# Layer kernel, batch 0: half 0 normalised ahead of half 1's statistics, transposes tile by tile, a weight load and the negations of the weights in other places

## The chip, the cores and the metric

One core of a Trainium2 chip. The metric is the device time of one execution in microseconds (us), taken as the median of several; lower is better. The profile comes from one more execution, recorded by the hardware profiler.

## What is computed

x has 4 batches of 512 tokens with 256 channels, all in float32. Cut to what matters:

```
xn = (x - mean(x)) / sqrt(var(x) + 1e-5)                   # per token
# recurrent part
i, f, g = xn @ Wi.T, xn @ Wf.T, xn @ Wg.T
gate = sigmoid(f);  v = silu(i) * (1 - gate)
o[t] = gate[t] * o[t-1] + v[t]                             # over the 512 tokens of a batch
o = o * rsqrt(mean(o*o) + 1e-5) * gnorm_w * g * sigmoid(g)
attn = o @ Wo.T
# feed-forward part
probs = softmax(xn @ w_router);  top 4 of 128 experts, weights renormalised
basis = silu(xn @ w_gate) * (xn @ w_up)                    # 8 groups of 128 channels
mixed = sum over the chosen experts and groups of (weight * mix) * basis
ffn = mixed @ w_down + (silu(xn @ s_gate) * (xn @ s_up)) @ s_down
out = x + attn + ffn
```

## The kernel before, in words

It is written for the five engines by hand: each has its own list of instructions in program order, and semaphores join them. Nothing schedules or reorders; what stands first in an engine's list runs first, and a waiting instruction holds all behind it on its engine.

Work goes batch by batch (b = 0 to 3). A batch is four tiles of 128 tokens (j); half h of a batch is tiles 2h and 2h + 1. Every float32 matrix product is made of three products of rounded parts: each operand is split into `hi` (rounded to fp32r) and `lo` (the rest), and the tensor engine adds hi*hi, lo*hi and hi*lo. For x this needs, per batch: statistics (`tile_stats`, `moments`), a power for 1/sqrt (gpsimd, L296 or L285), normalising (`half_norm` on the vector engine in batch 0, L505; gpsimd L288 in the others), transposes (tensor engine, L734), `high` (scalar engine), `low` (vector engine).

The recurrence weights `rec_w` (three matrices, w = 0, 1, 2) are loaded by the sync engine's queue and split by `rec_high` (scalar) and `rec_low` (vector). The routed weights `rou` (four pieces of 128x1024, 512 KB each) and `down` (640 KB) come through gpsimd's queue: a first transfer fills `rou_hi`, some engine writes its negative into `rou_lo` (`rou_negate`), and a second transfer that accumulates adds the original to it, so that `rou_lo` holds what the rounding lost (`rou_rest`, L303). `down` goes the same way (L437, L316). gpsimd issues these transfers in program order, between its own operations.

In a batch the tensor engine runs the recurrence products, the shared products (L719), the transpose of `chosen` (L806), the coefficient sums (L812), then the *units*: `unit(b, j, u)` makes `gate_ps[u]` and `up_ps[u]` for tile j in twelve products of 512 columns. The scalar engine takes silu of the gate (`act`, L405), the vector engine multiplies (`basis`, L576) and adds the four groups of a unit with their coefficients into `mixed` (L589 for the first, L592 for the rest; `mix(b, j, u)`). Ahead of the first transpose of `mixed` (L825) the tensor engine waits for `meansq` (L597), which stands on the vector engine behind `mix(b, 0, 0)` and `mix(b, 0, 1)`:

```
                unit(b, 1, 0)
                pe.wait_ge(meansq_ready, b + 1)
                mix_transpose(b, 0)
                unit(b, 1, 1)
```

gpsimd, after its transfers, does for each batch: `sumsq` (L319), the low parts of `gated` and of the shared part (L292, two each), the power on `meansq` (L327), and the normalising of the next batch.

Engines in the rows: PE is the tensor engine (PEld its weight loads), DVE the vector engine, ACT the scalar engine, POOL gpsimd, SP sync.

Of the kernel before, what the change touches and what calls it, by code (L numbers as in the profile page):

```python
# [22 lines left out]
def layer_kernel(nc, x, router_w, rec_w, shared_w, routed_w, down_w, gnorm, amps, escale, out):  # L23
    fp32 = mybir.dt.float32
    fp32r = mybir.dt.float32r
    ALU = mybir.AluOpType
    ACT = mybir.ActivationFunctionType
# [11 lines left out]
    NU = 2  # L39
# [10 lines left out]
    with ctx:  # L50
# [6 lines left out]
        def sem(name):  # L57
            return ctx.enter_context(nc.semaphore(name))
# [103 lines left out]
        shahi_ready = sem("shahi_ready")  # L162
        shalo_ready = sem("shalo_ready")
        rouneg_ready = sem("rouneg_ready")
        downneg_ready = sem("downneg_ready")
        mixw_steps = sem("mixw_steps")
        bn_ready = sem("bn_ready")
# [88 lines left out]
        @block.sync  # L256
        def _(sp):
            sp.dma_start(x_sb[0][:, 0:HT], x_v[0][:, 0:HT]).then_inc(x_half_loaded, 16)
            sp.dma_start(x_sb[0][:, HT:], x_v[0][:, HT:]).then_inc(x_loaded[0], 16)
            for w in range(3):  # L260
                sp.dma_start(rec_st[:, w], rec_w[w]).then_inc(rec_loaded[w], 16)
            sp.dma_start(sha_st[:], shared_w).then_inc(sha_loaded, 16)
            sp.dma_start(x_sb[1][:], x_v[1]).then_inc(x_loaded[1], 16)
            for b in range(NB):
                if 0 < b < LAST:
                    sp.wait_ge(gated_ready, b * DC + 1)
                    sp.dma_start(x_sb[(b + 1) % 2][:], x_v[b + 1]).then_inc(x_loaded[b + 1], 16)
                for j in range(NT):
                    sp.wait_ge(out_ready, b * NT + j + 1)
                    sp.dma_start(out_v[b, j], out_sb[j][:]).then_inc(out_stored[j], 16)  # L270
            for j in range(NT):
                sp.wait_ge(out_stored[j], 16 * NB)

        @block.gpsimd
        def _(pool):
# [27 lines left out]
                nc.gpsimd.dma_start(rou_lo[:, w], routed_w[w], accum_op=ALU.add).then_inc(roulo_loaded[w], 16)  # L303

            half_rstd(0)
            rou_round(0)
            rou_round(1)
            half_rstd(1)
            rou_round(2)
            rou_round(3)  # L310
            nc.gpsimd.dma_start(down_hi[:], down_w).then_inc(downhi_loaded, 16)
            for w in range(2 * NU):
                pool.wait_ge(rouneg_ready, w + 1)
                rou_rest(w)
            pool.wait_ge(downneg_ready, 1)
            nc.gpsimd.dma_start(down_lo[:], down_w, accum_op=ALU.add).then_inc(downlo_loaded, 16)  # L316
# [17 lines left out]
        def _(sc):  # L334
# [76 lines left out]
            for b in range(NB):  # L411
                if b == 0:
                    rec_high(0)
                    rec_high(1)
                    high(0, 0)
                    rec_high(2)
                    whole(0, 0)
                    high(0, 1)
                    sc.wait_ge(sha_loaded, 16)
                    nc.scalar.activation(sha_hi[:], sha_st[:], ACT.Copy).then_inc(shahi_ready, 1)  # L420
                    whole(0, 1)
                    rou_negate(0)
                    rou_negate(1)
                    take_logits(0)
                    for d in range(DC):
                        forget(0, d)
                    for j in range(NT):
                        exps(0, j)
                    rou_negate(2)
                    rou_negate(3)  # L430
                    for d in range(DC):
                        inputs(0, d)
                        outgate(0, d)
                    for d in range(DC):
                        shared_act(0, d)
                    sc.wait_ge(downhi_loaded, 16)
                    nc.scalar.activation(down_lo[:], down_hi[:].bitcast(fp32), ACT.Copy, scale=-1.0).then_inc(downneg_ready, 1)  # L437
                    take_chosenT(0)
                    for d in range(DC):
                        square(0, d)  # L440
                    for d in range(DC):
                        gated_high(0, d)
                else:
                    for d in range(DC):
                        for j in range(d * HT, (d + 1) * HT):
                            exps(b, j)
                        forget(b, d)
                    for d in range(DC):
                        inputs(b, d)
                        outgate(b, d)  # L450
                        square(b, d)
                    take_chosenT(b)
                    for d in range(DC):
                        gated_high(b, d)
                        shared_act(b, d)
                if b == 0:
                    unit_act(0, 0, 0)
                for d in range(DC):
                    shared_high(b, d)
                if b > 0:  # L460
                    unit_act(b, 0, 0)
                unit_act(b, 0, 1)
                unit_act(b, 1, 0)
                take_mixedT(b, 0)
                unit_act(b, 1, 1)
                unit_act(b, 2, 0)
                take_mixedT(b, 1)
                if b < LAST:
                    high(b + 1, 0)
                    high(b + 1, 1)  # L470
                unit_act(b, 2, 1)
                if b < LAST:
                    whole(b + 1, 0)
                    whole(b + 1, 1)
                unit_act(b, 3, 0)
                take_mixedT(b, 2)
                unit_act(b, 3, 1)
                if b < LAST:
                    take_mixedT(b, 3)
                    take_logits(b + 1)  # L480
                else:
                    take_mixedT(b, 3)

        @block.vector
        def _(dve):
# [27 lines left out]
            def rec_low(w):  # L513
                dve.wait_ge(rechi_ready, w + 1)
                nc.vector.tensor_tensor(rec_lo[:, w], rec_st[:, w], rec_hi[:, w].bitcast(fp32),
                                        ALU.subtract).then_inc(reclo_ready, 1)

            def find(b):
                wait_apart(dve, logits_ready, b + 1)
# [103 lines left out]
            dve.wait_ge(x_half_loaded, 16)  # L623
            tile_stats(0, slice(0, HT))
            moments(0, slice(0, HT))
            dve.wait_ge(x_loaded[0], 16)
            tile_stats(0, slice(HT, NT))
            half_norm(0)
            rec_low(0)
            moments(0, slice(HT, NT))  # L630
            low(0, 0)
            half_norm(1)
# [23 lines left out]
            for b in range(NB):  # L656
                for d in range(DC):
                    decays(b, d)
                if b == 0:
                    choose(0)  # L660
                    stats(1)
                    recur(0, 0)
                    recur(0, 1)
                    gate(0, 0)
# [14 lines left out]
                if 0 < b < LAST:  # L679
                    stats(b + 1)  # L680
                mix(b, 0, 0)
                mix(b, 0, 1)
                mean_square(b)
                mix(b, 1, 0)
# [30 lines left out]
        def _(pe):  # L715
# [11 lines left out]
                return last  # L727

            def transposes(b, h):
                pe.wait_ge(xn_ready, b * NT + (h + 1) * HT)  # L730
                for k in range(KC):
                    for t in range(HT):
                        c = (k * HT + t) * P
                        last = nc.tensor.transpose(xt_ps[b][h][:, c:c + P], xn[:, HT * h + t, k * P:(k + 1) * P], ident[:])  # L734
                last.then_inc(xt_ready, 1)
# [250 lines left out]
```

## Time and profile before

| | |
|---|---|
| median of 3 runs | 212.9 us (212.87 to 212.96) |
| the profiled execution | 212.73 us, its span 210.9 us |
| PE | busy 204.7 us (97% of the span), 1127 matmuls |
| PEld | busy 174.7 us (83%) |
| DVE | busy 146.0 us (69%) |
| ACT | busy 91.4 us (43%) |
| POOL | busy 57.9 us (27%) |
| mean granted clock of TensorE | 1.000 |

The span is the time from the first to the last instruction; about 1.8 us lie around it. A share of the span is an average over stages: an engine that is busy for 69% can still be the one that is waited for in a certain stretch. What was waited for is told by the chain of waits, which goes back from the last instruction to what released it, step by step, and by the timelines of single engines.

### The profile page before, as it was taken

Reading aid. Unit: us, or ns where it says so; the run is one execution under the profiler, and the core shown is the slowest. Engines: PE = TensorE matmul, PEld = TensorE weight load, DVE = VectorE, ACT = ScalarE, POOL = GpSimd, SP = SyncE. Lnnn points to the kernel's source line nnn. Section 1 sums busy time; section 2 is a strip of 40 time slices with the busy share of each in tenths; the row PEclk is TensorE's granted clock in tenths of the full one; section 3 lists DMA queues with packets and bytes.
Section 4 is the critical chain, followed back from the end, with each engine's and each line's share of the span. In section 5 each row is a group of like instructions: output and inputs, shape, how many; then the busy total and the mean of one; then the engine's idle time right before and its main releaser. Section 6 shows DMA issues by size and latency. Waiting matters only on the chain.

```text
span 210.9 us, 3141 instructions
## 1 busy us (share of the span) xinstructions
PE 204.7 (97%) x1127; PEld 174.7 (83%) x1127; DVE 146.0 (69%) x387; ACT 91.4 (43%) x177; POOL 57.9 (27%) x62
## 2 busy tenths in 40 slices
PE   7999989999999999999999999999999999999994
PEld 7899778788897878888898778888899778888883
DVE  2777779779585937678677756687688563666764
ACT  2579973233249453116129654213417773221120
POOL 1631276660000083490000065192000038020000
PEclk9999999999999999999999999999999999999999
DMA  4999991000000200000001020000001000000001
GB/s 127 375 410 240 169 165 36 3 25 2 25 28 25 78 23 3 0 0 25 28 9 41 0 99 5 0 2 25 27 1 50 2 0 3 0 2 25 3 25 50
DMA packets 7040, 11.36 MB, mean 54 GB/s; under 512 B 1008, under 2 KB 5232, under 8 KB 7024
## 3 DMA queue, kind: packets, MB, share of 16 engines
q0 software_dynamic: 1440, 5.51, 10.9%
q1 hardware_dynamic: 5008, 5.51, 7.6%
q10 hardware_dynamic: 576, 0.14, 0.4%
q8 instruction: 9, 0.15, 0.3%
q14 instruction: 7, 0.06, 0.1%
HBM read 9.05 MB, written 2.10 MB: 53 GB/s over the span
## 4 chain that ended last, share of the span: by engine, by line
PE 72%; ACT 11%; DVE 9%; issue 3%; DMA 3%; SPq 1%; DVEq 0%
PE gate_ps L797 20%; PE up_ps L797 19%; PE proj L726 9%; PE wide L719 9%; DMA rec_st<-rec_w 3%; PE wide L742 3%; ACT L375 2%; DVE mixed L592 2%; PE up_ps L726 2%; PE aux L812 2%; DVE si L537 2%; DVE state L541 2%; ACT si L375 1%; PE wide L734 1%; ACT th L371 1%
## 5 line engine op out<-in xcount | busy, mean ns | idle before, releaser
L405 ACT ACTIVATE act<-gate_ps 128x512 f32<-128x512 f32 x32 | 19.1, 598 | 76.7 <-PE gate_ps L797 76.7
L592 DVE SCALAR_TENSOR_TENSOR mixed<-basis,coef,mixed 128x128 f32<-128x128 f32 x112 | 41.4, 370 | 4.0
L576 DVE TENSOR_TENSOR basis<-act,up_ps 128x512 f32<-128x512 f32 x32 | 22.0, 688 | 26.7 <-ACT act L405 26.7
L319 POOL TENSOR_TENSOR state<-state 128x512 f32<-128x512 f32 x4 | 5.1, 1276 | 86.1 <-ACT state L383 86.1
L797 PE MATMUL gate_ps<-rou_hi,xT_hi 128*128 128x512 f32 x64 | 26.6, 416 | 0.0
L797 PE MATMUL gate_ps<-rou_hi,xT_lo 128*128 128x512 f32 x64 | 25.3, 396 | 0.0
L797 PE MATMUL up_ps<-rou_hi,xT_hi 128*128 128x512 f32 x64 | 25.3, 395 | 0.0
L797 PE MATMUL up_ps<-rou_hi,xT_lo 128*128 128x512 f32 x64 | 25.2, 394 | 0.0
L797 PE MATMUL up_ps<-rou_lo,xT_hi 128*128 128x512 f32 x64 | 25.2, 394 | 0.0
L797 PE MATMUL gate_ps<-rou_lo,xT_hi 128*128 128x512 f32 x64 | 25.1, 392 | 0.0
L719 PE MATMUL wide<-xT_hi,rec_hi 128*128 128x512 f32 (+1 forms) x40 | 15.7, 391 | 0.0
L288 POOL TENSOR_SCALAR xn<-x_sb,mv,rstd 128x256 f32<-128x256 f32 x12 | 15.2, 1280 | 0.6 <-POOL rstd L285 0.6
L719 PE MATMUL wide<-xT_hi,rec_lo 128*128 128x512 f32 (+1 forms) x40 | 15.4, 384 | 0.0
L719 PE MATMUL wide<-xT_lo,rec_hi 128*128 128x512 f32 (+1 forms) x40 | 15.3, 383 | 0.0
L797 PEld LDWEIGHTS gate_ps<-rou_hi,xT_lo 128*128 128x128 f32 x64 | 12.1, 189 | 2.8
L797 PEld LDWEIGHTS up_ps<-rou_hi,xT_lo 128*128 128x128 f32 x64 | 12.0, 188 | 2.8
L797 PEld LDWEIGHTS up_ps<-rou_hi,xT_hi 128*128 128x128 f32 x64 | 12.0, 188 | 2.8
L797 PEld LDWEIGHTS up_ps<-rou_lo,xT_hi 128*128 128x128 f32 x64 | 12.0, 188 | 2.8
L797 PEld LDWEIGHTS gate_ps<-rou_hi,xT_hi 128*128 128x128 f32 x64 | 12.1, 189 | 2.6
L797 PEld LDWEIGHTS gate_ps<-rou_lo,xT_hi 128*128 128x128 f32 x64 | 12.1, 189 | 1.7
L719 PE MATMUL wide<-xT_hi,sha_hi 128*128 128x512 f32 x30 | 12.5, 415 | 0.5 <-ACT sha_act L395 0.5
L719 PE MATMUL wide<-xT_hi,sha_lo 128*128 128x512 f32 x30 | 11.8, 394 | 0.0
(185 smaller groups left out, 464.2 us busy)
## 6 DMA issues: line engine op xcount, KB each, us to landing
rou_hi<-routed_w POOLq DMA_DIRECT2D x4, 512.0 KB, 6.4
rou_lo<-routed_w POOLq DMA_DIRECT2D x4, 512.0 KB, 7.0
out<-out_sb SPq DMA_DIRECT2D x16, 128.0 KB, 1.7
x_sb<-x SPq DMA_DIRECT2D x3, 512.0 KB, 3.6
rec_st<-rec_w SPq DMA_DIRECT2D x3, 256.0 KB, 5.6
down_hi<-down_w POOLq DMA_DIRECT2D x1, 640.0 KB, 8.1
down_lo<-down_w POOLq DMA_DIRECT2D x1, 640.0 KB, 6.2
x_sb<-x SPq DMA_DIRECT2D x2, 256.0 KB, 3.9
```

The source lines that it names most:

```text
L288: nc.gpsimd.tensor_scalar(xn[:, j], x_sb[b % 2][:, j], mv[:, j, 0:1], rstd[:, j:j + 1], ALU.subtract, ALU.mult).then_inc(xn_ready, 1)
L319: nc.gpsimd.tensor_tensor(sumsq, state2[:, 0], state2[:, 1], ALU.add).then_inc(sumsq_ready, 1)
L375: nc.scalar.activation(si[:, d], input_ps[b][d][:], ACT.Silu).then_inc(si_ready, 1)
L405: nc.scalar.activation(act[u][:], gate_ps[u][:], ACT.Silu).then_inc(act_ready[u], 1)
L537: nc.vector.scalar_tensor_tensor(inflow[:, d], th[:, d], -1.0, si[:, d], ALU.add, ALU.mult).then_inc(inflow_ready, 1)
L541: nc.vector.tensor_tensor_scan(state[:, d], decay[:, d], inflow[:, d], 0.0, ALU.mult, ALU.add).then_inc(state_ready, 1)
L576: nc.vector.tensor_tensor(basis[u][:], act[u][:], up_ps[u][:], ALU.mult).then_inc(basis_ready[u], 1)
L592: nc.vector.scalar_tensor_tensor(m[:], basis[u][:, k * P:(k + 1) * P], c, m[:], ALU.mult, ALU.add).then_inc(mix_steps, 1)
L719: last = nc.tensor.matmul(ps, a, c, start=(n == 0), stop=(n == len(terms) - 1))
L726: last = nc.tensor.matmul(ps, a, c, start=(start and n == 0), stop=(stop and n == len(terms) - 1))
L742: last = nc.tensor.matmul(router_ps[b][:, j * NE:(j + 1) * NE], xT[:, k, j * P:(j + 1) * P], router_sb[:, k], start=(k == 0), stop=(k == K ...
L797: last = nc.tensor.matmul(ps[:], part[:, k, s], r[:, w, k], start=(k == 0 and n == 0 and r is rou_hi), stop=(k == KC - 1 and n == 1 and r ...
```

## The change

Seven edits, all in the work of batch 0 and the loads at the start. Vector engine: `half_norm(0)` and `rec_low(0)` stand ahead of the statistics of half 1; the negations of the routed weights 2 and 3 are done here (with a semaphore of their own), after `choose(0)`; the statistics of batch 1 move from there to between `mix(0, 0, 0)` and `mix(0, 0, 1)`. Scalar engine: it no longer does those two negations, and the negation of `down` moves from ahead of `chosenT` to behind `gated_high`. gpsimd: all four `rou_hi` transfers are issued ahead of `half_rstd(1)`. Sync: weight 0 of the recurrence is loaded ahead of x's second half. Tensor engine: a transpose waits for its own tile of `xn` and no longer for the half.

```diff
@@ sync @@
             sp.dma_start(x_sb[0][:, 0:HT], x_v[0][:, 0:HT]).then_inc(x_half_loaded, 16)
+            sp.dma_start(rec_st[:, 0], rec_w[0]).then_inc(rec_loaded[0], 16)
             sp.dma_start(x_sb[0][:, HT:], x_v[0][:, HT:]).then_inc(x_loaded[0], 16)
-            for w in range(3):
+            for w in range(1, 3):
@@ gpsimd @@
             half_rstd(0)
-            rou_round(0)
-            rou_round(1)
+            for w in range(2 * NU):
+                rou_round(w)
             half_rstd(1)
-            rou_round(2)
-            rou_round(3)
...
-                pool.wait_ge(rouneg_ready, w + 1)
+                if w < 2:
+                    pool.wait_ge(rouneg_ready, w + 1)
+                else:
+                    pool.wait_ge(rouneg2_ready, w - 1)
                 rou_rest(w)
@@ scalar @@
                         exps(0, j)
-                    rou_negate(2)
-                    rou_negate(3)
...
                     for d in range(DC):
                         shared_act(0, d)
+                    take_chosenT(0)
+                    for d in range(DC):
+                        square(0, d)
+                    for d in range(DC):
+                        gated_high(0, d)
                     sc.wait_ge(downhi_loaded, 16)
                     nc.scalar.activation(down_lo[:], down_hi[:].bitcast(fp32), ACT.Copy, scale=-1.0).then_inc(downneg_ready, 1)
-                    take_chosenT(0)
-                    for d in range(DC):
-                        square(0, d)
-                    for d in range(DC):
-                        gated_high(0, d)
@@ vector @@
+            def rou_negate(w):
+                dve.wait_ge(rouhi_loaded[w], 16)
+                nc.vector.tensor_scalar(rou_lo[:, w], rou_hi[:, w].bitcast(fp32), -1.0, None, ALU.mult).then_inc(rouneg2_ready, 1)
+
...
             moments(0, slice(0, HT))
+            half_norm(0)
+            rec_low(0)
             dve.wait_ge(x_loaded[0], 16)
             tile_stats(0, slice(HT, NT))
-            half_norm(0)
-            rec_low(0)
             moments(0, slice(HT, NT))
...
                     choose(0)
-                    stats(1)
+                    for w in range(2, 2 * NU):
+                        rou_negate(w)
...
                 mix(b, 0, 0)
+                if b == 0:
+                    stats(1)
                 mix(b, 0, 1)
@@ tensor @@
             def transposes(b, h):
-                pe.wait_ge(xn_ready, b * NT + (h + 1) * HT)
-                for k in range(KC):
-                    for t in range(HT):
+                for t in range(HT):
+                    pe.wait_ge(xn_ready, b * NT + h * HT + t + 1)
+                    for k in range(KC):
```

In program order, the vector engine's rows of batch 0 from `choose` (L553) to `meansq` (L597), before; `BN_STATS` to `vareps` are the statistics of batch 1:

```order
L553 SCALAR_TENSOR_TENSOR chosen<-marked,expd 128x512
L488 BN_STATS bn<-x_sb 128x6 x4
L493 BN_AGGR mv<-bn 128x2 x4
L495 TENSOR_SCALAR vareps<-mv 128x4
L537 SCALAR_TENSOR_TENSOR si<-th,si 128x512
...
L589 TENSOR_SCALAR mixed<-basis,coef 128x128
L592 SCALAR_TENSOR_TENSOR mixed<-basis,coef,mixed 128x128 x3
L576 TENSOR_TENSOR basis<-act,up_ps 128x512
L592 SCALAR_TENSOR_TENSOR mixed<-basis,coef,mixed 128x128 x4
L597 TENSOR_SCALAR meansq<-aux 128x4
```

The same place in the changed kernel (its line numbers are a few higher):

```order
L558 SCALAR_TENSOR_TENSOR chosen<-marked,expd 128x512
L521 TENSOR_SCALAR rou_lo<-rou_hi 128x1024 x2
L542 SCALAR_TENSOR_TENSOR si<-th,si 128x512
...
L594 TENSOR_SCALAR mixed<-basis,coef 128x128
L597 SCALAR_TENSOR_TENSOR mixed<-basis,coef,mixed 128x128 x3
L489 BN_STATS bn<-x_sb 128x6 x4
L494 BN_AGGR mv<-bn 128x2 x4
L496 TENSOR_SCALAR vareps<-mv 128x4
L581 TENSOR_TENSOR basis<-act,up_ps 128x512
L597 SCALAR_TENSOR_TENSOR mixed<-basis,coef,mixed 128x128 x4
L602 TENSOR_SCALAR meansq<-aux 128x4
```

The two negations take the place of the statistics, and the statistics stand between the first and the second half of tile 0's `mixed` operations, ahead of `meansq`.

The scalar engine's rows of batch 0 from behind the exponentials to the first `act` (`state` is `square`'s output, `down_lo` the negation of `down`), before:

```order
L353 ACTIVATE rou_lo<-rou_hi 128x1024 x2
L375 ACT_TABLE_LOAD
L375 ACTIVATE si<-gate_ps 128x512
L379 ACTIVATE gs<-up_ps 128x512
L375 ACTIVATE si<-gate_ps 128x512
L379 ACTIVATE gs<-up_ps 128x512
L395 ACTIVATE sha_act<-wide 128x512 x2
L437 ACTIVATE down_lo<-down_hi 128x1280
L387 ACTIVATE chosenT<-aux 128x512
L383 ACTIVATE state<-state 128x512 x2
L391 ACTIVATE gated_hi<-decay 128x512 x2
L405 ACTIVATE act<-gate_ps 128x512
```

And in the changed kernel:

```order
L378 ACT_TABLE_LOAD
L378 ACTIVATE si<-gate_ps 128x512
L382 ACTIVATE gs<-up_ps 128x512
L378 ACTIVATE si<-gate_ps 128x512
L382 ACTIVATE gs<-up_ps 128x512
L398 ACTIVATE sha_act<-wide 128x512 x2
L390 ACTIVATE chosenT<-aux 128x512
L386 ACTIVATE state<-state 128x512 x2
L394 ACTIVATE gated_hi<-decay 128x512 x2
L443 ACTIVATE down_lo<-down_hi 128x1280
L408 ACTIVATE act<-gate_ps 128x512
```

The two `rou_lo` rows ahead of the table load are gone, and the `down_lo` row has gone from ahead of `chosenT` to behind `gated_hi`. gpsimd's own row for `down_lo` keeps its place ahead of `sumsq` and the low parts:

```order
L305 DMA rou_lo<-routed_w 128x1024 x4
L319 DMA down_lo<-down_w 128x1280
L322 TENSOR_TENSOR state<-state 128x512
L294 TENSOR_TENSOR gated_lo<-decay,gated_hi 128x512 x2
L294 TENSOR_TENSOR sha_l<-sha_act,sha_h 128x512 x2
L330 TENSOR_TENSOR rpow<-meansq,neghalf 128x4
```

## Rows read from the trace of the kernel before

**Rows 1.** Timeline of the vector engine, then the chain of waits, first 10 us (start, duration)
```profile
6.72 0.72 DVE L505 TENSOR_SCALAR xn<-x_sb,mv,rstd 128x256 f32<-128x256 f32 x2
...
2.24 5.58 DMA rec_st<-rec_w
...
7.85 0.63 ACT rec_hi L362
...
9.11 0.48 PE wide L761 x2
```

**Rows 2.** Chain of waits from 17 to 50 us (start, duration, engine and line)
```profile
19.65 1.90 ACT rou_lo L353 x2
...
25.91 1.15 ACT down_lo L437
27.06 0.49 ACT chosenT L387
...
32.61 1.21 DVE mixed L589
...
33.84 1.27 DVE mixed L592
```

**Rows 3.** Timeline of the tensor engine, 20 to 40 us (in brackets idle and releaser)
```profile
24.38 0.60 PE L806 MATMUL aux<-ident,chosen 128*128 128x128 f32 x4
25.47 0.50 PE L719 MATMUL wide<-xT_hi,sha_hi 128*128 128x512 f32 x1 [0.49 <-ACT sha_act L395]
25.81 0.39 PE L719 MATMUL wide<-xT_lo,sha_hi 128*128 128x512 f32 x1
...
26.73 0.40 PE L719 MATMUL wide<-xT_hi,sha_lo 128*128 128x512 f32 x1
27.69 1.03 PE L812 MATMUL aux<-mixw,chosenT 128*128 128x9 f32 x8 [0.56 <-ACT chosenT L387]
...
37.70 0.40 PE L797 MATMUL up_ps<-rou_lo,xT_hi 128*128 128x512 f32 x1
38.17 0.31 PE L825 MATMUL aux<-ident,mixed 128*128 128x128 f32 x1
```

**Rows 4.** Timeline of the vector engine, 18 to 50 us
```profile
20.46 1.40 DVE L488 BATCH_NORM_STATS2 bn<-x_sb 128x6 f32<-128x256 f32 x4
...
23.49 0.69 DVE L537 SCALAR_TENSOR_TENSOR si<-th,si 128x512 f32<-128x512 f32 x1 [0.57 <-ACT si L375]
...
27.34 1.39 DVE L547 SCALAR_TENSOR_TENSOR decay<-gs,gnorm_sb,state 128x512 f32<-128x512 f32 x2
...
35.80 0.68 DVE L576 TENSOR_TENSOR basis<-act,up_ps 128x512 f32<-128x512 f32 x1
...
37.94 0.15 DVE L597 TENSOR_SCALAR meansq<-aux 128x4 f32<-128x4 f32 x1
```

**Rows 5.** Timeline of gpsimd, 18 to 50 us
```profile
27.35 0.85 POOL L316 DMA_DIRECT2D down_lo<-down_w  x1 [4.67 <-ACT down_lo L437]
28.66 1.30 POOL L319 TENSOR_TENSOR state<-state 128x512 f32<-128x512 f32 x1 [0.47 <-ACT state L383]
...
32.44 2.53 POOL L292 TENSOR_TENSOR sha_l<-sha_act,sha_h 128x512 fp32r<-128x512 f32 x2
```

**Rows 6.** Timeline of the vector engine in batch 1, 78 to 84 us
```profile
82.53 1.13 DVE L592 SCALAR_TENSOR_TENSOR mixed<-basis,coef,mixed 128x128 f32<-128x128 f32 x3
```

**Rows 7.** The vector engine's groups by form (count, busy us, mean ns, idle)
```profile
L533 DVE TENSOR_SCALAR decay<-th 128x512 f32<-128x512 f32 x8 | 3.3, 425 | 3.4 <-ACT th L371 3.4
...
L651 DVE TENSOR_TENSOR sha_lo<-sha_st,sha_hi 128x1024 fp32r<-128x1024 f32 x1 | 1.2, 1219 | 0.0
```

**Rows 8.** Line L303 from 20 to 22.5 us (issue starts, then issue to landing)
```profile
L303 POOL DMA_DIRECT2D rou_lo<-routed_w x2: 845/846/846, 20.9 to 21.8; - x2
...
DMA to landing us min/median/max: 5.8/6.7/7.6
```

More of the change, by code:

```diff
@@ L164, in layer_kernel @@
         rouneg_ready = sem("rouneg_ready")
+        rouneg2_ready = sem("rouneg2_ready")
         downneg_ready = sem("downneg_ready")
@@ L435, in _ @@
                         shared_act(0, d)
-                    sc.wait_ge(downhi_loaded, 16)
-                    nc.scalar.activation(down_lo[:], down_hi[:].bitcast(fp32), ACT.Copy, scale=-1.0).then_inc(downneg_ready, 1)
                     take_chosenT(0)
@@ L442, in _ @@
                         gated_high(0, d)
+                    sc.wait_ge(downhi_loaded, 16)
+                    nc.scalar.activation(down_lo[:], down_hi[:].bitcast(fp32), ACT.Copy, scale=-1.0).then_inc(downneg_ready, 1)
                 else:
```

## Prediction

> **What bounds the kernel now.** I read the page first: the tensor engine is busy for 97% of the span, so only its idle time, or a wait in front of it, can move the result. Then I read the chain of waits twice, in the first 10 us and from 17 to 50 us, because the diff touches batch 0 alone.
>
> Until about 9 us the chain runs through the transfer of the second recurrence weight, not through x: it lands at about 7.8, `rec_high(1)` follows at 7.85, `high(0, 0)` queues behind that, and the first products start at 9.11 [rows 1]. From 19.65 it runs through the scalar engine: two negations of the routed weights (1.90 us) with the table load and the silu group behind them, and later the negation of `down_hi` (1.15 us) with `chosenT` behind it [rows 2]. The tensor engine feels this as two gaps: 0.49 us before the last shared product, which `sha_act` releases, and 0.56 us before the coefficient sums, which `chosenT` releases [rows 3]. From 31.8 to 38.1 the chain is on the vector engine: `basis`, the eight `mixed` operations, `meansq`. The reader is to see two things there. The tensor engine's last product ahead of the transpose runs from 37.70 for 0.40 us, to 38.10, and the transpose that waits for `meansq` starts at 38.17 [rows 3]. So vector engine (its `meansq` ends at 38.09 [rows 4]) and tensor engine arrive together, with no slack. And the first two `mixed` operations take 1.21 and 1.27 us [rows 2], where three in batch 1 take 1.13 together [rows 6].
>
> **The head.** Three parts belong together: normalising half 0 before the second half's statistics, transposes tile by tile, and weight 0 ahead of x's second half. Now half 0 is normalised from 6.72 to 7.44 [rows 1]. Its scales come earlier than the statistics that stand in front of it, so it may end some 0.7 us sooner. But `high(0, 0)` stands behind `rec_high(1)` on the scalar engine, and weight 1 keeps its place behind the same bytes (x twice, weight 0). So it lands at 7.8 as before and the products still start at 9.1. x's second half lands about 1 us later, where the vector engine now does half 0 and `rec_low(0)` first; the second half's statistics had been finished behind `rec_low(0)` too. I price the head at 0, with bounds of -0.7 us (the whole of the earlier normalisation, were weight 1 early) and +0.3 us. The four `rou_hi` issues in one row on gpsimd lie between the two small `rstd` operations, in a stretch in which it waited for the second half's moments; 0.
>
> **The scalar engine.** It loses 1.90 us of negations ahead of the table load and 1.15 us ahead of `chosenT` [rows 2]. The silu group begins 1.9 us earlier. The `sha_act` that now releases the tensor engine at 25.47 is then done near 23.5, before the chosen-transpose ends (24.38 + 0.60 = 24.98), and `chosenT` runs at once, from 25.0 to 25.65, while the last shared product still runs. Both gaps close. That product then starts near 24.85 instead of 25.47 (a start after a gap costs some 0.1 more than one step), its six matmuls follow one another at 0.23 us (25.81 to 26.73 is four steps) and it is over at 26.26. The coefficient sums start there and not at 27.69 [rows 3]: **1.43 us gained**, and some hundredths more without the restart. The first unit and its `basis` move with them, and the first `mixed` operation can start at 31.15 where it stood at 32.61 [rows 2].
>
> **The vector engine.** Before `recur` it loses the statistics of batch 1 and gets two negations of 1024 columns. No row has this form. One source of 512 columns takes 425 ns with an immediate scalar, two sources of 1024 take 1219 ns [rows 7]. Bounds are therefore about 0.6 and 1.2 us each. I take 0.65, by the first row, which has the same form. They end at 20.46 + 1.3 = 21.8; `si` is ready by then, so `recur` starts at 21.8 instead of 23.49 and the gates (27.34 + 1.39 = 28.73 now) end at 27.0 [rows 4]. The last `rou_lo` transfer is issued about 0.4 us later than now and lands at about 29.8 (now 21.8 + 7.6 = 29.4 [rows 8]); the second unit wants it one unit of twelve products after the first unit's start: the coefficient sums take about 0.9 us from 26.26, the unit twelve steps of 0.235, so at about 30.0. That term is 0, and up to 0.6 us late is hidden by what comes next.
>
> **gpsimd.** The `down` negation now stands behind both `gated_high`: 27.65 to 28.85. gpsimd's queue is in order: `down_lo` is issued, then `sumsq`, two `gated_lo`, two `sha_l`. At present the negation ends at 27.07 and the issue starts at 27.35 for 0.85; the five operations run from 28.66 to 34.97, 1.26 us each [rows 5]. With 28.85 the issue runs from 29.13 to 29.98 and the five from 30.0 to 36.3. So while the vector engine comes 1.45 us earlier, these come 1.3 us later, and the overlap grows from 2.4 to about 5.2 us.
>
> That matters because the two slow `mixed` operations both end within 0.15 us of the end of a gpsimd tensor_tensor (33.7 and 34.97) [rows 2, 5]: each is held until that one is over. With ends at 31.25, 32.5, 33.8 and 35.05, the four operations of the first unit end at 31.35, 32.6, 33.9 and 35.15: 4.0 us, where unheld ones take about 1.45 [rows 6]. Then the change inserts **the statistics of batch 1** right there. It takes 2.46 us now, from 20.46 to the 0.57 us of idle before 23.49 [rows 4]: 37.6. What remains is `basis` and four operations to the end of `meansq`, 37.94 + 0.15 - 35.80 = 2.29 [rows 4]: it ends at 39.9 where it ended at 38.09.
>
> **Sum.** The tensor engine wants `meansq` at 38.10 - 1.45 = 36.65 and gets it at 39.9, an idle of 3.25 us: its next transpose is 1.8 us later than before. Behind it the tensor engine sets the pace again; gpsimd's normalisation of batch 1 hangs on the same `meansq` and keeps its distance. The profiled execution took 212.73 us (its span 210.9 and 1.8 around it), 0.17 under the median of 212.9. 212.73 + 1.8 = 214.5, against the median 214.7.
>
> **Rivals.** (a) *The hold doesn't come back.* If the long rows had another cause, the four operations take 1.45: 31.15 + 1.45 + 2.46 + 2.29 = 37.35, 0.75 us earlier than now: **212.2, faster**. In general each held operation costs about 0.9; it decides at one held operation, where the result is no change (213.0), against three and a bit in my sum. Against it: two of two such operations beside a gpsimd tensor_tensor were held; for it: it is only two. The Trainium skill (SBUF — State Buffer, "SBUF: two separate sides") has gpsimd and a vector operation with two SBUF inputs take one port pair as an exclusive lock, held for the whole instruction. By that rule all four are held, which is the sum above. The trace agrees for the 1.21 and 1.27 us rows [rows 2].
>
> (b) *The negations take 1.2 us each.* Then `recur` starts at 22.9, all of gpsimd's row moves another 1.1 us back and stays in front of each `mixed` operation: 212.9 + 1.8 + 1.1 = 215.8.
>
> (c) *The order of the head moves the start.* If weight 1 or x lands at another time, everything behind moves with it, by -0.7 to +0.3: 214.0 to 215.0 with the rest as in my sum. It changes size, not sign.
>
> (d) *The new idle of 3.25 us lowers the tensor engine's clock.* No row of this trace has the tensor engine below the full granted clock, and its longest gap in the stretch is 0.56 us [rows 3], so no row prices it; as a bound, one unit of twelve products (2.8 us) at half the rate is +2.8: 217.5. The Trainium skill (TensorE: Matmul & The Clock Gate, "What's actually happening") has an idle array fall back from 2.4 to 1.2 GHz; no row here shows a fall.
>
> **Chances and range.** My sum with three to four operations held 0.58, (b) 0.13, (d) 0.06, (a) 0.15, one or so held or the terms cancelling 0.08; (c) lies inside these. My own case reaches from 213.8 to 215.5. The range goes from 212.8, which takes in the case of one held operation, to 216.0 for (b); (a) and (d) are left out. A measurement tells 0.2% (0.43 us) from no change. Faster 0.17, same 0.06, slower 0.77.
>
> **What would show it.** Right: the coefficient sums start near 26.3 with no gap before them; gpsimd's five operations run from about 30 to 36.3; the first unit's four `mixed` rows take about 4 us; the statistics stand at about 35 to 37.6; the tensor engine is idle for about 3 us before its first `mixed` transpose; and the rest is the kernel before, shifted. Wrong: `mixed` rows of 0.3 to 0.4 us in that stretch, a first product clearly before 9.0, or negations above 1 us. The prediction falls most easily with the count of held operations.

## The result and the profile after

The changed kernel takes **218.92 us** (217.98 to 219.53, 6 runs) against 212.93 us (212.87 to 213.19, 6 runs): ratio 1.0274, 95% interval 1.0249 to 1.0299, so it is 6.0 us slower. The profiled execution has a span of 217.1 us (210.9 before) and a mean granted clock of 0.984 (1.000 before).

The head first: the timeline of all engines from 5 to 10 us (start, duration), answering [rows 1].

```profile
5.88 0.80 DVE L506 TENSOR_SCALAR xn<-x_sb,mv,rstd 128x256 f32<-128x256 f32 x2 [0.91 <-POOL rstd L298]
...
6.97 0.60 PE L742 MATMUL aux<-ident,xn 128*128 128x128 f32 x4
...
7.96 0.63 ACT L365 ACTIVATE rec_hi<-rec_st 128x512 fp32r<-128x512 f32 x1 [2.10 <-DMA rec_st<-rec_w]
...
9.22 0.48 PE L769 MATMUL wide<-xT_hi,rec_hi 128*128 128x256 f32 x2 [0.99 <-ACT xT_hi L346]
```

Half 0 is normalised 0.84 us earlier and transposed at 6.97, and then waits: `rec_high(1)`, which waits for weight 1, starts at 7.96, and the first product starts at 9.22 where it started at 9.11.

The tensor engine from 24 to 49 us, answering [rows 3]:

```profile
24.78 0.48 PE L727 MATMUL wide<-xT_hi,sha_hi 128*128 128x512 f32 x1
...
26.26 0.95 PE L820 MATMUL aux<-mixw,chosenT 128*128 128x9 f32 x8
...
36.29 0.40 PE L805 MATMUL up_ps<-rou_lo,xT_hi 128*128 128x512 f32 x1
42.26 0.45 PE L833 MATMUL aux<-ident,mixed 128*128 128x128 f32 x1 [5.57 <-DVE meansq L602]
42.40 0.77 PE L805 MATMUL gate_ps<-rou_hi,xT_hi 128*128 128x512 f32 x1
...
47.40 0.28 PE L734 MATMUL proj<-down_hi,gated_hi 128*128 128x256 f32 x1
```

The last shared product starts at 24.78 and the coefficient sums at 26.26, with no gap before either: the scalar engine's gain is all there. Then there are 5.57 us of idle ahead of the transpose at 42.26, which stood at 38.17.

The vector engine, answering [rows 4] and the two held rows of [rows 2]:

```profile
20.56 1.30 DVE L521 TENSOR_SCALAR rou_lo<-rou_hi 128x1024 fp32r<-128x1024 f32 x2
...
26.01 1.39 DVE L552 SCALAR_TENSOR_TENSOR decay<-gs,gnorm_sb,state 128x512 f32<-128x512 f32 x2
...
31.10 5.66 DVE L594 TENSOR_SCALAR mixed<-basis,coef 128x128 f32<-128x128 f32 x1
36.80 1.13 DVE L597 SCALAR_TENSOR_TENSOR mixed<-basis,coef,mixed 128x128 f32<-128x128 f32 x3
37.84 1.40 DVE L489 BATCH_NORM_STATS2 bn<-x_sb 128x6 f32<-128x256 f32 x4
...
39.88 0.69 DVE L581 TENSOR_TENSOR basis<-act,up_ps 128x512 f32<-128x512 f32 x1
...
42.03 0.15 DVE L602 TENSOR_SCALAR meansq<-aux 128x4 f32<-128x4 f32 x1
```

The two negations take 1.30 us and the gates end at 27.4. Then one `mixed` operation of 128 columns stands for **5.66 us**. gpsimd in the same stretch, answering [rows 5]:

```profile
29.53 0.85 POOL L319 DMA_DIRECT2D down_lo<-down_w  x1 [6.26 <-ACT down_lo L443]
30.09 1.62 POOL L322 TENSOR_TENSOR state<-state 128x512 f32<-128x512 f32 x1
31.34 2.83 POOL L294 TENSOR_TENSOR gated_lo<-decay,gated_hi 128x512 fp32r<-128x512 f32 x2
33.82 2.85 POOL L294 TENSOR_TENSOR sha_l<-sha_act,sha_h 128x512 fp32r<-128x512 f32 x2
```

Its row ends at 36.67, and the `mixed` operation ends at 36.76. It was not held by one gpsimd operation but by all that were left. The rest is as expected: three more `mixed` operations in 1.13, the statistics from 37.84 to 39.88, `meansq` over at 42.18.

The granted clock by windows of 1 us (columns: stretch and its length, PE, PEld, DVE, ACT and POOL busy with counts, granted clock, DMA share, GB/s):

```profile
40.00:41.00 1.00, 0.00 (x0) 0.00 (x0) 0.93 (x3) 0.00 (x0) 0.00 (x0) 0.63 0.00 0
...
42.00:43.00 1.00, 0.74 (x3) 0.66 (x4) 0.96 (x4) 0.25 (x1) 0.73 (x1) 0.50 0.00 0
...
47.00:48.00 1.00, 1.00 (x9) 0.93 (x8) 0.26 (x1) 0.60 (x1) 1.00 (x2) 0.96 0.00 0
```

Between 40 and 41 us, in the tensor engine's idle from 36.7 to 42.3, the granted clock goes from 1.00 to 0.50 (from 2.4 to 1.2 GHz). It is 0.50 for nearly all of the next unit, and back in the window from 47. The unit of twelve products behind the transpose takes 5.00 us, from 42.40 to the start of what follows it at 47.40. In the kernel before the same unit took 2.87, from 38.30 to 41.17:

```profile
38.30 0.47 PE L797 MATMUL gate_ps<-rou_hi,xT_hi 128*128 128x512 f32 x1
...
41.17 0.28 PE L726 MATMUL proj<-down_hi,gated_hi 128*128 128x256 f32 x1
```

So the span's 6.2 us are **4.09 us** of a later `meansq` (42.26 - 38.17) and **2.13 us** of lower clock (5.00 - 2.87).

### The profile page after: what moved, and what is told of

Its sections match the earlier page's. It is cut to its first block, busy times and chain, and to the rows that moved or that the text cites. A ratio compares the mean times of both kernels' runs of the same rounds, so it can differ in the third digit from the quotient of the medians.

```text
span 217.1 us, 3141 instructions
## 1 busy us (share of the span) xinstructions
PE 205.8 (95%) x1127; PEld 175.7 (81%) x1127; DVE 150.5 (69%) x389; ACT 89.9 (41%) x175; POOL 57.8 (27%) x62
## 4 chain that ended last, share of the span: by engine, by line
PE 74%; DVE 11%; ACT 7%; issue 3%; DMA 3%; SPq 1%; DVEq 0%
PE gate_ps L805 20%; PE up_ps L805 19%; PE wide L727 10%; PE proj L734 9%; DMA rec_st<-rec_w 3%; DVE mixed L594 3%; PE wide L750 2%; PE up_ps L734 2%; DVE si L542 2%; PE aux L820 2%; DVE state L546 2%; ACT L378 2%; DVE mixed L597 2%; PE wide L742 1%; ACT th L374 1%
## 5 line engine op out<-in xcount | busy, mean ns | idle before, releaser
L597 DVE SCALAR_TENSOR_TENSOR mixed<-basis,coef,mixed 128x128 f32<-128x128 f32 x112 | 40.4, 361 | 4.0
L805 PE MATMUL gate_ps<-rou_hi,xT_hi 128*128 128x512 f32 x64 | 27.2, 425 | 0.0
L805 PE MATMUL gate_ps<-rou_hi,xT_lo 128*128 128x512 f32 x64 | 25.8, 403 | 0.0
L805 PE MATMUL up_ps<-rou_hi,xT_lo 128*128 128x512 f32 x64 | 25.7, 402 | 0.0
L805 PE MATMUL gate_ps<-rou_lo,xT_hi 128*128 128x512 f32 x64 | 25.6, 400 | 0.0
L412 ACT ACTIVATE mixedT_hi<-aux 128x128 fp32r<-128x128 f32 x16 | 4.4, 277 | 19.3 <-PE aux L833 19.3
```

What stands on the lines that cost most here:

```text
L412: nc.scalar.activation(mixedT_hi[:], aux[:, 0:P], ACT.Copy).then_inc(mixedThi_ready, 1)
L597: nc.vector.scalar_tensor_tensor(m[:], basis[u][:, k * P:(k + 1) * P], c, m[:], ALU.mult, ALU.add).then_inc(mix_steps, 1)
L805: last = nc.tensor.matmul(ps[:], part[:, k, s], r[:, w, k], start=(k == 0 and n == 0 and r is rou_hi), stop=(k == KC - 1 and n == 1 and r ...
```

## Experiments

Ratios are to the kernel before, run on the same chip beside each.

| run | us, median (range, runs) | ratio, 95% interval | `meansq` ends | PE idle ahead of the transpose |
|---|---|---|---|---|
| before | 212.93 | 1 | 38.09 | none over 0.1 |
| changed | 218.92 (217.98 to 219.53, 6) | 1.0274 (1.0249 to 1.0299) | 42.18 | 5.57 |
| e1 head only | 212.66 (212.28 to 212.94, 10) | 0.9993 (0.9979 to 1.0007) | 38.04 | none over 0.1 |
| e2 statistics first | 216.12 (216.05 to 216.35, 4) | 1.0163 (1.0145 to 1.0182) | 40.15 | 3.57 |
| e3 down back | 214.72 (213.17 to 215.94, 9) | 1.0078 (1.0047 to 1.0109) | 39.12 | 2.12 |
| e4 gap filled | 216.68 (216.19 to 216.94, 4) | 1.0185 (1.0162 to 1.0208) | 42.25 | 0.68 left |
| e5 both back | 211.74 (211.62 to 211.84, 4) | 0.9947 (0.9932 to 0.9961) | 37.15 | 0.17 |
| e6 gate at one | 216.36 (214.81 to 217.46, 4) | 1.0140 (1.0099 to 1.0180) | 40.22 | 3.33 |
| e7 gate at four | 214.32 (213.45 to 215.73, 6) | 1.0072 (1.0036 to 1.0108) | 38.75 | 2.48 |
| e8 all moved | 211.50 (211.18 to 211.79, 4) | 0.9935 (0.9918 to 0.9953) | 36.37 | none |
| e9 gpsimd later | 217.34 (216.51 to 218.05, 4) | 1.0190 (1.0157 to 1.0224) | 40.97 | 3.80 |
| e10 issue inside | 217.38 (216.77 to 217.85, 4) | 1.0204 (1.0177 to 1.0230) | 40.59 | 4.10 |

### e1: the head alone

The kernel before with the edits of sync, of the `rou_hi` issues, of `half_norm(0)` and of the transposes.

> The kernel before with the head edits alone: half 0 normalised first, transposes tile by tile, recurrence weight 0 ahead of x's second half, four rou_hi issues in a row. Negations and statistics stay where they were. My theory: the head is worth nothing, because the first products hang on weight 1; first product at about 9.2 (9.11 before, 9.22 in the changed kernel), time 212.9 to 213.1. Rival (the head carries part of the loss, by the longer idle of the tensor engine before 9.2): clearly above 213.4.

The tensor engine's timeline at 9 us:

```profile
9.07 0.48 PE L760 MATMUL wide<-xT_hi,rec_hi 128*128 128x256 f32 x2 [0.54 <-ACT xT_hi L342]
```

First product at 9.07, no difference in the time: the head is worth nothing, either way.

### e2: the statistics ahead of the mixed operations

```diff
+                if b == 0:
+                    stats(1)
                 mix(b, 0, 0)
-                if b == 0:
-                    stats(1)
                 mix(b, 0, 1)
```

> The changed kernel with the statistics of batch 1 ahead of the first unit's mixed operations instead of behind them. My theory: statistics (one input) are not held by gpsimd, so they run inside the stretch in which the first mixed operation would be held (31.1 to 36.7), the first mixed operation ends near 36.7 as before, and meansq comes 2.1 us earlier, near 40.1. The tensor engine's idle shrinks from 5.6 to 3.4 us; if the clock then keeps its level another 2 us come back: 216.8 without, 214.7 with. Rival (the vector engine is simply over-filled and anything held moves too): no change, 218.9.

The vector engine's timeline:

```profile
30.89 1.40 DVE L489 BATCH_NORM_STATS2 bn<-x_sb 128x6 f32<-128x256 f32 x4
...
32.85 3.74 DVE L496 TENSOR_SCALAR vareps<-mv 128x4 f32<-128x4 f32 x1
...
40.00 0.15 DVE L602 TENSOR_SCALAR meansq<-aux 128x4 f32<-128x4 f32 x1
```

`meansq` comes 2.03 us earlier, as expected: the `bn_stats` operations run beside gpsimd unhindered (1.40 us for four, as elsewhere). But the last operation of the statistics, a tensor_scalar on 4 columns, is now the one that is held, 3.74 us, to 36.59. The clock fell all the same behind 3.57 us of idle, so only the first half of the expectation came back. The time, 216.12 us, is still 0.7 under the 216.8 expected for that case: the mean clock was 0.991 or 0.992 in all four executions, and 0.984 in five of the six of the changed kernel.

### e3: the negation of down back ahead of chosenT

```diff
                         shared_act(0, d)
+                    sc.wait_ge(downhi_loaded, 16)
+                    nc.scalar.activation(down_lo[:], down_hi[:].bitcast(fp32), ACT.Copy, scale=-1.0).then_inc(downneg_ready, 1)
                     take_chosenT(0)
...
                         gated_high(0, d)
-                    sc.wait_ge(downhi_loaded, 16)
-                    nc.scalar.activation(down_lo[:], down_hi[:].bitcast(fp32), ACT.Copy, scale=-1.0).then_inc(downneg_ready, 1)
```

> The changed kernel with the negation of down back ahead of chosenT. The scalar engine is idle there for 0.97 us, so chosenT comes 0.3 us later and the tensor engine loses nothing. gpsimd issues down_lo at about 25.6 and its five operations end near 33.2 instead of 36.7. My theory: the first mixed operation is released there, 3.4 us sooner, and the rest is as in the changed kernel: meansq near 38.7, idle of the tensor engine 2.1 us, no fall of the clock, 213.5 us. Rival (hold and place of gpsimd's row do not matter): 218.9.

The vector engine's timeline of e3:

```profile
31.49 1.29 DVE L594 TENSOR_SCALAR mixed<-basis,coef 128x128 f32<-128x128 f32 x1
32.82 2.04 DVE L597 SCALAR_TENSOR_TENSOR mixed<-basis,coef,mixed 128x128 f32<-128x128 f32 x3
...
38.97 0.15 DVE L602 TENSOR_SCALAR meansq<-aux 128x4 f32<-128x4 f32 x1
```

The hold is back to what it was before the change: two operations, 1.29 and 1.27 us, each beside one gpsimd operation, and not one hold to the end of the row as I had expected. The placing of the `down` negation alone is worth 3.06 us of `meansq`. Against the expectation the clock fell here too, between 39 and 40 us, with an idle of only 2.12 us:

```profile
38.00:39.00 1.00, 0.00 (x0) 0.00 (x0) 0.93 (x4) 0.00 (x0) 0.00 (x0) 1.00 0.00 0
39.00:40.00 1.00, 0.80 (x3) 0.73 (x4) 0.96 (x4) 0.28 (x1) 0.80 (x1) 0.56 0.00 0
40.00:41.00 1.00, 1.00 (x4) 0.81 (x3) 0.89 (x4) 0.00 (x0) 0.78 (x3) 0.50 0.00 0
...
43.00:44.00 1.00, 1.00 (x7) 0.86 (x6) 0.00 (x0) 0.58 (x1) 1.00 (x2) 1.00 0.00 0
```

And not in each execution: three of nine had a mean clock of 1.000 and took 213.17 to 213.57 us, which is the time expected; six had 0.989 to 0.992 and took 214.52 to 215.94. The fall costs some 1.5 us here.

### e4: the gap filled

```diff
                 unit(b, 1, 0)
+                if b == 0:
+                    pe.wait_ge(sha_ready, 2)
+                    for _ in range(45):
+                        nc.tensor.transpose(wide[1][:, 0:P], ident[:], ident[:])
                 pe.wait_ge(meansq_ready, b + 1)
```

> The changed kernel with 45 more transposes of ident (about 5 us of work, into a bank that is free, result unused) in the tensor engine's gap ahead of its wait for meansq. Nothing else moves. My theory: about 2 of the 6 us are the lowered clock after the gap; with the fillers the granted clock stays at 1.00 and the unit behind takes 2.9 us instead of 5.0: 216.8 us. Rival (the clock row is a by-product and costs nothing, or fillers do not hold it): 218.9.

The window from 42 us of e4, with the columns as above:

```profile
42.00:43.00 1.00, 0.67 (x4) 0.62 (x5) 0.96 (x4) 0.28 (x1) 0.67 (x1) 1.00 0.00 0
```

The granted clock, 0.50 in the same window of the changed kernel, stays at 1.00 and the time is 216.7 us, with `meansq` where it was in the changed kernel. The ratio goes from 1.0274 to 1.0185, which is 1.9 us; the unit's rows above say 2.13. The lowered clock is a third of the loss.

### e5: both moves undone

e2 and e3 together.

> The changed kernel with both moves undone in part: the negation of down ahead of chosenT and the statistics of batch 1 ahead of the first unit's mixed operations. My theory (the loss is gpsimd's late row, then the statistics, then the clock): gpsimd's row ends at 33.9 as in the run with down alone, statistics run beside it, their last operation is held until 33.9, meansq ends near 37.8, the tensor engine (ready at 37.1) idles 0.7 us, no fall of the clock: 212.5 us. Rival (the two losses overlap and cannot be undone together): above 213.5.

The vector engine of e5:

```profile
32.95 0.64 DVE L496 TENSOR_SCALAR vareps<-mv 128x4 f32<-128x4 f32 x1
33.50 0.28 DVE L594 TENSOR_SCALAR mixed<-basis,coef 128x128 f32<-128x128 f32 x1
...
37.00 0.15 DVE L602 TENSOR_SCALAR meansq<-aux 128x4 f32<-128x4 f32 x1
```

`meansq` ends at 37.15, 0.94 us ahead of the kernel before, and the result is 1.2 us faster than it. The held operation is released at 33.59. The rival falls; my own sum was 0.8 us too high (212.5 for 211.74), as `meansq` came 0.65 us before the 37.8 expected.

### e6: why it was held through all

```diff
+                if b == 0:
+                    pool.wait_ge(mix_steps, 1)
                 for d in range(DC):
                     pool.wait_ge(gatedhi_ready, b * DC + d + 1)
```

> The changed kernel in which gpsimd waits for the first mixed operation ahead of its first gated_lo. This tells why the first mixed operation was held through five gpsimd operations here and through one in the kernel before. Theory H1: the vector engine gets in only where gpsimd's next operation is not yet ready, for whatever is ready follows without a gap. Then the first mixed operation ends at about 31.8, and the second is held through the four operations that follow, to about 36.9: meansq comes where it came (42.0), 218.9 us. Theory H2: something about gpsimd's first operation behind a DMA issue; once let in, the two engines alternate: four mixed operations over by about 35.7, meansq near 39.9, 216 us.

The vector engine of e6:

```profile
31.22 0.64 DVE L596 TENSOR_SCALAR mixed<-basis,coef 128x128 f32<-128x128 f32 x1
31.89 4.07 DVE L599 SCALAR_TENSOR_TENSOR mixed<-basis,coef,mixed 128x128 f32<-128x128 f32 x3
...
40.07 0.15 DVE L604 TENSOR_SCALAR meansq<-aux 128x4 f32<-128x4 f32 x1
```

H1, by which a row of ready gpsimd operations lets nothing in, falls. The first operation ends at 31.86, and the other three, with all four gpsimd operations ready, take 4.07 us together, one gpsimd operation each. This is the pattern that the prediction had assumed, and its one execution without a fall of the clock (mean 0.999) took 214.81 us, beside the 214.7 predicted; the three with the fall took 216.35 to 217.46. The nearness of the first is in part luck: the holds took 0.7 us more than forecast, and the statistics 0.4 less. The idle is 3.33 us here, close to the 3.25 that the prediction had: behind such an idle the fall costs 1.5 to 2.7 us and comes more often than not.

### e7: gpsimd waits for all four

The same edit with `mix_steps` at 4.

> The changed kernel in which gpsimd waits for all four mixed operations of the first unit ahead of gated_lo. H1 and H2 both: these four take 1.6 us (31.1 to 32.8), then gpsimd's four run from 32.8 to 37.9, beside the statistics (held at most at their last, small operation). H1: that last operation or the next mixed one is held to 37.9, then four take 1.5: meansq near 39.5 to 40.2, 215.9 to 216.6 with the fall of the clock. H2: meansq near 38.3, 213.5.

The vector engine of e7:

```profile
30.83 0.65 DVE L596 TENSOR_SCALAR mixed<-basis,coef 128x128 f32<-128x128 f32 x1
31.52 1.13 DVE L599 SCALAR_TENSOR_TENSOR mixed<-basis,coef,mixed 128x128 f32<-128x128 f32 x3
...
34.52 0.76 DVE L498 TENSOR_SCALAR vareps<-mv 128x4 f32<-128x4 f32 x1
...
38.60 0.15 DVE L604 TENSOR_SCALAR meansq<-aux 128x4 f32<-128x4 f32 x1
```

The four take 0.65 + 1.13 us. Behind the statistics two more operations are held once each (four take 2.79 where 1.51 is free), and `meansq` ends at 38.75: nearer to the 38.3 of H2, with one held at a time, than to the 39.5 of H1. The time splits by the clock as in e3: 213.45 to 213.74 with 0.998 to 1.000, 214.91 to 215.73 with 0.991 or 0.992.

### e8: all moved out of the way

```diff
@@ gpsimd @@
-            pool.wait_ge(downneg_ready, 1)
-            nc.gpsimd.dma_start(down_lo[:], down_w, accum_op=ALU.add).then_inc(downlo_loaded, 16)
...
                     low_part(gated_lo[:, d], gated[:, d], gated_hi[:, d], gatedlo_ready)
+                if b == 0:
+                    pool.wait_ge(downneg_ready, 1)
+                    nc.gpsimd.dma_start(down_lo[:], down_w, accum_op=ALU.add).then_inc(downlo_loaded, 16)
                 for d in range(DC):
+                    if b > 0:
-                    pool.wait_ge(shah_ready, b * DC + d + 1)
-                    low_part(sha_l[:, d], sha[:, d], sha_h[:, d], shal_ready)
+                        pool.wait_ge(shah_ready, b * DC + d + 1)
+                        low_part(sha_l[:, d], sha[:, d], sha_h[:, d], shal_ready)
@@ scalar: shared_high(0, d) ahead of unit_act(0, 0, 0), the negation of down behind it @@
@@ vector @@
                     shared_mul(0, 1)
+                    for d in range(DC):
+                        dve.wait_ge(shah_ready, d + 1)
+                        nc.vector.tensor_tensor(sha_l[:, d], sha[:, d], sha_h[:, d].bitcast(fp32), ALU.subtract).then_inc(shal_ready, 1)
                     basis_mul(0, 0, 0)
...
                 mean_square(b)
+                if b == 0:
+                    stats(1)
```

> The changed kernel rearranged so that nothing holds the mixed operations and nothing new stands ahead of meansq: shared_high ahead of the first act; its low part on the vector engine, in its idle time before basis; the negation of down behind the first act, its transfer behind gated_lo in gpsimd's queue; the statistics of batch 1 behind meansq. My theory: gpsimd's row ends near 30.6, before the first mixed operation; meansq ends near 35.9, the tensor engine never waits, and what is left is the scalar engine's gain of 1.4 to 1.5 us: 211.4 us. Rival (the gain is given back later, by gpsimd's normalisation or down_lo landing late): 212.5 or above.

The vector engine of e8:

```profile
29.21 2.88 DVE L677 TENSOR_TENSOR sha_l<-sha_act,sha_h 128x512 fp32r<-128x512 f32 x2
...
32.72 0.28 DVE L594 TENSOR_SCALAR mixed<-basis,coef 128x128 f32<-128x128 f32 x1
...
36.22 0.15 DVE L602 TENSOR_SCALAR meansq<-aux 128x4 f32<-128x4 f32 x1
```

The two `sha_l` operations on the vector engine, which have two inputs, were themselves held beside `gated_lo` (2.88 us for two, and gpsimd's two took 3.00 where they take 2.55 in the kernel before), so `basis` came at 32.0; there is enough room, `meansq` ends at 36.37 and the tensor engine does not wait. 211.5 us, the expected 1.4 us faster than before, within 0.1. It is the fastest kernel of this study, with e5 0.24 us behind it.

### e9 and e10: gpsimd's row and the issue ahead of it

e9 puts a wait between gpsimd's issue of `down_lo` and `sumsq`; e10 moves the issue from ahead of `sumsq` to behind it.

```diff
+                if b == 0:
+                    pool.wait_ge(basis_ready[0], 1)
                 pool.wait_ge(state2_ready, b * DC + DC)
```

> The changed kernel in which gpsimd waits for the first basis (31.06) between its issue of down_lo and sumsq, so that its five operations start 1 us later than in the changed kernel and do not follow the issue directly. Theory H2 (ready operations that follow a DMA issue directly are queued so closely that a waiting vector operation is never let in; otherwise the two engines alternate): the row runs from 31.1 to 37.4, the four mixed operations are held by one gpsimd operation each and end near 36.2, meansq comes near 40.4 instead of 42.0, 216.5 us with the fall of the clock, though gpsimd is later. Rival (the hold lasts as long as gpsimd has ready work): the first mixed operation ends at 37.4, meansq near 42.7, 219.5.

The vector engine of e9:

```profile
31.38 1.42 DVE L596 TENSOR_SCALAR mixed<-basis,coef 128x128 f32<-128x128 f32 x1
32.83 3.88 DVE L599 SCALAR_TENSOR_TENSOR mixed<-basis,coef,mixed 128x128 f32<-128x128 f32 x3
...
40.82 0.15 DVE L604 TENSOR_SCALAR meansq<-aux 128x4 f32<-128x4 f32 x1
```

```diff
                 nc.gpsimd.tensor_tensor(sumsq, state2[:, 0], state2[:, 1], ALU.add).then_inc(sumsq_ready, 1)
+                if b == 0:
+                    pool.wait_ge(downneg_ready, 1)
+                    nc.gpsimd.dma_start(down_lo[:], down_w, accum_op=ALU.add).then_inc(downlo_loaded, 16)
```

> The changed kernel with the issue of down_lo between sumsq and gated_lo in gpsimd's queue. sumsq then runs at about 26.8, the issue from 29.5, and four operations follow it directly, to about 35.4. Theory H2: the first mixed operation (31.1) is held through all four, to about 35.5, meansq near 40.8, 216.9 us with the fall of the clock. Rival (nothing special behind an issue, the engines alternate): four mixed operations of 1.25 us each, the first over by 31.9 or 33.1, meansq near 40.0.

gpsimd's issue in the timeline of e10, and then its vector engine:

```profile
29.16 0.86 POOL L323 DMA_DIRECT2D down_lo<-down_w  x1 [0.97 <-ACT down_lo L444]
```

```profile
30.73 4.43 DVE L595 TENSOR_SCALAR mixed<-basis,coef 128x128 f32<-128x128 f32 x1
35.20 1.13 DVE L598 SCALAR_TENSOR_TENSOR mixed<-basis,coef,mixed 128x128 f32<-128x128 f32 x3
...
40.44 0.15 DVE L603 TENSOR_SCALAR meansq<-aux 128x4 f32<-128x4 f32 x1
```

In e9 gpsimd's row starts 1.3 us later than in the changed kernel and ends at 37.85, and yet the first `mixed` operation ends at 32.80 and the kernel is faster by 1.6 us: the four are held once each. `meansq` and the time are some 0.6 and 0.8 us later than H2 had them, and far from the rival's 42.7 and 219.5. In e10 four operations follow the issue directly, and the first `mixed` operation is held through all four, to 35.16. Both patterns are as H2 has them, by which it is the issue directly ahead of the row: in e10 gpsimd waits too (0.97 us), but ahead of the issue and not behind it. In every kernel here in which ready operations follow a DMA issue directly, and a vector operation waits (the changed kernel, e2, e4, e10), it is held to the row's end; in those where a wait stands between (before, e3, e6, e7, e9), it gets in behind one operation. The shortest idle that such a wait left gpsimd was 0.17 us (e6).

## Why the prediction was wrong

It said 214.7 us (212.8 to 216.0), slower; measured 218.92. The direction was right, for the reason given: held `mixed` operations, and the statistics ahead of `meansq`. The size was not, and two steps failed.

**The head at 0**: right. 9.22 and 9.11 in the profiles, and e1 alone is 0.9993 (0.9979 to 1.0007).

**The scalar engine's 1.43 us**: right. The coefficient sums moved from 27.69 to 26.26, and e8, which keeps this and takes away the rest, is 1.4 us faster than before.

**The negations at 0.65 us each**: right, 1.30 us for two. **gpsimd's row from 30.0 to 36.3**: 30.09 (beside the end of its issue, at 30.38) to 36.67, near enough.

**The four `mixed` operations in 4.0 us, each held until one gpsimd operation is over**: wrong, and the first cause of the miss. The four took 6.74 us (31.10 to 37.84), 2.74 more. The two rows that this came from had gpsimd's operations behind a semaphore wait; the change lets them follow the DMA issue with every wait already satisfied, and there the vector engine is not let in between. e9 and e10 show it from both sides, and e6 shows that with a wait in the row the four take 4.74 us, 0.7 more than the step had.

**The statistics at 2.46 us**: 2.04 us (37.84 to 39.88); the 2.46 held waits of that place. It takes 0.4 us off. **The remaining 2.29 us**: 2.30.

So `meansq` was to be 1.8 us late and was 4.1: 1.8 + 2.74 - 0.42 = 4.1.

**The clock, kept as rival (d) with a chance of 0.06 and left out of the sum**: the second failed step. I took 3.25 us of idle as harmless because no row before showed a fall. It fell, and cost 2.13 us in the changed kernel; e4 takes it away with the idle filled, and e3 and e7 show it in some executions behind 2.1 to 2.5 us of idle. Its bound of 2.8 us held. This step alone was about enough to leave the range: e6, with the holds much as forecast and `meansq` 0.3 us later, has a median of 216.36 us. The rule of the Trainium skill (TensorE: Matmul & The Clock Gate, "What's actually happening"), by which an idle array falls back to 1.2 GHz, is what the row of 0.50 shows.

**Rival (a)**, no hold at all, is excluded by the 5.66 us row. The exclusive lock of the Trainium skill (SBUF — State Buffer, "SBUF: two separate sides") is one between gpsimd and a vector operation that has two SBUF inputs or runs in a mode that uses both of the vector engine's ports, and whichever starts first keeps it for its whole instruction. The runs agree with it in part. Held beside a gpsimd tensor_tensor were `mixed` operations and the `sha_l` of e8, with two SBUF inputs, and also the first `mixed` operation and, in e2, the last of the statistics, each a tensor_scalar on one tensor; whether these two ran in such a mode no run shows. Not held were `bn_stats` and `basis`, one of whose inputs lies in PSUM. Taken one instruction at a time the lock would give a hold of some 1.3 us; the 5.66 us through five is not that, and the measurement decides. And the vector engine's inputs alone don't decide: beside gpsimd's normalising, a tensor_scalar that reads SBUF, four `mixed` operations with two SBUF inputs took 1.78 us in the kernel before, where 1.51 is free:

```profile
40.86 5.00 POOL L288 TENSOR_SCALAR xn<-x_sb,mv,rstd 128x256 f32<-128x256 f32 x4 [0.22 <-POOL rstd L285]
...
42.34 1.78 DVE L592 SCALAR_TENSOR_TENSOR mixed<-basis,coef,mixed 128x128 f32<-128x128 f32 x4
```

What stays open: why an issue directly ahead makes the difference. In those rows each gpsimd operation is recorded as starting about 0.35 us before the end of the one in front, in the others 0.04; that is a mark of it, not shown to be its cause.

## What to carry to other kernels

Removing work ahead of a stage shifts the engines in time against one another, so ask which vector operations now stand beside a row of gpsimd tensor operations, and whether that row is one in which all waits are already satisfied; a semaphore wait ahead of it or inside it, or the row moved earlier, brought `meansq` forward by 1.2 to 3.4 us here (e9, e6, e3, e7). Work moved out of a stage whose engine looks idle has to land where that engine isn't awaited: the statistics cost nothing beside a held stretch or behind `meansq`, and 2 us ahead of it. Price a new idle of the tensor engine twice, as itself and as a possible fall of the granted clock behind it: here some 1.5 us behind idles of 2.12 and 2.48 us when it came, 1.5 to 2.7 behind 3.33, 2.13 behind 5.57.

## What the runs showed of the hardware that was not expected

- A vector operation that normally takes 0.29 us stood for 5.66 us beside five gpsimd operations that start 1.25 us apart; delaying gpsimd's row by 1.3 us made it 1.42 us.
- The granted clock stood at 0.50 for nearly a whole unit of twelve products behind 5.57 us of idle. With idles of 2.12 and 2.48 us in the profiled executions, it was lowered in 9 of the 15 executions of e3 and e7 (their mean clocks of 0.989 to 0.992) and not in the other 6 (0.998 to 1.000).
- Times spread with it: 217.98 to 219.53 us in the changed kernel and 213.17 to 215.94 in e3, against 211.62 to 211.84 in e5, which has no such idle.
- 45 transposes of ident in the changed kernel's idle of 5.57 us, 5.08 us of them, were enough to keep the granted clock at 1.00 (e4).
- Four `mixed` operations with two SBUF inputs took 1.78 us beside gpsimd's tensor_scalar, where 1.51 is free; beside its tensor_tensors three such took 4.07 us in e6, where 1.13 is free.
